# Projections and key transposes of a 32-head attention in four column tiles of 32, and a norm moved one place forward on ScalarE

### What does this kernel compute?

```python
q = x @ Wq.T                                  # x: 100 tokens x 256
kv = jnp.concatenate([context @ Wk.T, context @ Wv.T], axis=-1).reshape(b, m, 32, 8, 2)
k = kv[..., 0].transpose(0, 2, 1, 3)
v = kv[..., 1].transpose(0, 2, 1, 3)
q = _rmsnorm(q)                               # t * rsqrt(mean(t * t) + 1e-6), per head
k = _rmsnorm(k)
scores = jnp.einsum('bhnd,bhmd->bhnm', q, k) * 8 ** -0.5
attn = jax.nn.softmax(scores, axis=-1)
out = jnp.einsum('bhnm,bhmd->bhnd', attn, v)
...
x = x + out                                   # then feed-forward, and three more such pairs
```

### Which lines change?

Every matmul of the projection becomes up to four, each with 32 columns of the stationary operand (the tokens) and the 32 partitions of PSUM that belong to them. Every key transpose becomes four in the same way. The scores only get the shared helper and stay as they are. On ScalarE the norm of tile s-1 is put behind round 0 of the exponentials instead of behind round 1.

```diff
+def stripes(m):
+    return [slice(at, min(m, at + COLUMNS)) for at in range(0, m, COLUMNS)]
...
             for j, (tokens, weights) in enumerate(pairs):
-                last = nc.tensor.matmul(k.psum[0:MSZ[t], KV, :], tokens, weights, start=(j == 0), stop=(j == len(pairs) - 1))
+                for rows in stripes(MSZ[t]):
+                    last = nc.tensor.matmul(k.psum[rows, KV, :], tokens[:, rows], weights, start=(j == 0), stop=(j == len(pairs) - 1))
...
             for g in range(G0):
-                last = nc.tensor.transpose(ktp[:, g * P:g * P + MSZ[t]], flat[0:MSZ[t], g * P:(g + 1) * P],
-                                           k.ident16[0:MSZ[t], 0:MSZ[t]])
+                for rows in stripes(P):
+                    last = nc.tensor.transpose(ktp[rows, g * P:g * P + MSZ[t]], flat[0:MSZ[t], g * P + rows.start:g * P + rows.stop],
+                                               k.ident16[0:MSZ[t], 0:MSZ[t]])
...
             for g in (2 * r, 2 * r + 1):
-                for at in range(0, MSZ[t], COLUMNS):
-                    rows = slice(at, min(MSZ[t], at + COLUMNS))
+                for rows in stripes(MSZ[t]):
...
                 if r == 0 and s == 0:
                     queries.act_sums(act, (0,))
-                if r == 1 and 1 < s <= NT:
+                if r == 0 and 1 < s <= NT:
                     norm(s - 1)
```

### Where does the old version spend its time?

One profiled execution on the slowest core, in us unless ns is written; L12 is line 12 of the kernel. 1 busy time (PEld: TensorE's weight loads), 2 busy tenths in 40 slices (PEclk: granted clock), 3 DMA queues, 4 the chain that ended last, 5 costly groups with the idle time before them and its releaser, 6 DMA issues.

```text
span 646.9 us, 14087 instructions; the slowest of 8 cores (639.7 to 646.9 us)
## 1 busy us (share of the span) xinstructions
PE 604.1 (93%) x5773; PEld 456.4 (71%) x5773; DVE 434.9 (67%) x1023; ACT 320.5 (50%) x643; POOL 99.4 (15%) x132
## 2 busy tenths in 40 slices
PE   5799998999998999999999999999999999999995
PEld 3545665567996799554577776545777789998594
DVE  5798778664445366698788886987888865335315
ACT  3667676775312322576655554775555542224211
POOL 3263333110230024000000000000000002751000
PEclk9999999999999999999999999999999999999887
DMA  8930000000278616400000000000000001658100
GB/s 247 293 88 4 2 4 2 3 3 4 77 220 242 204 50 188 153 1 1 1 1 2 2 1 1 0 2 2 1 1 2 1 2 50 189 166 211 49 0 14
DMA packets 17321, 40.11 MB, mean 62 GB/s; under 512 B 1922, under 2 KB 12038, under 8 KB 17002
## 3 DMA queue, kind: packets, MB, share of 16 engines
q1 hardware_dynamic: 17258, 39.22, 20.7%
HBM read 39.01 MB, written 0.20 MB: 61 GB/s over the span
## 4 chain that ended last, share of the span: by engine, by line
PE 77%; ACT 11%; DVE 10%; issue 3%; POOL 0%; DVEq 0%; ACTq 0%; POOLq 0%
PE psum L930 11%; PE psum L1708 8%; PE psum L1649 6%; PE psum L597 6%; PE psum L937 6%; PE psum L583 5%; PE psum L553 5%; ACT g_pr L1809 5%; PE psum L1732 4%; PE psum L1718 3%; PE psum L1307 2%; PE psum L1745 2%; PE psum L1328 2%; PE psum L1668 2%; PE psum L1695 2%
## 5 line engine op out<-in xcount | busy, mean ns | idle before, releaser
L995 POOL TENSOR_TENSOR m_h<-m_hu,m_WB 128x200 f32<-128x200 f32 x56 | 37.0, 664 | 396.7 <-ACT m_WB L983 353.5
L666 ACT ACTIVATE a_pr<-psum 128x800 f32<-128x800 f32 (+1 forms) x96 | 77.2, 834 | 36.0 <-PE psum L583 33.9
L930 PE MATMUL psum<-XT,W 128*128 128x200 f32 x448 | 84.8, 334 | 0.0
L1820 ACT ACTIVATE g_pt<-psum 128x500 f16<-128x500 f32 (+1 forms) x96 | 44.4, 499 | 66.3 <-PE psum L1718 66.3
L1708 PE MATMUL psum<-g_KT,g_QT 128*100 128x512 f16 (+1 forms) x288 | 64.6, 369 | 12.3 <-ACT g_pr L1809 11.6
L930 PEld LDWEIGHTS psum<-XT,W 128*128 128x128 f32 x448 | 75.5, 190 | 0.1
L1649 PE MATMUL psum<-g_Wkv,ctx_parts 128*128 128x512 f16 (+1 forms) x288 | 68.4, 379 | 0.0
L1912 DVE TENSOR_TENSOR g_pt<-psum,g_pt 128x500 f16<-128x500 f32 (+1 forms) x96 | 51.7, 568 | 17.4 <-ACT g_pt L1820 17.3
L1900 DVE TENSOR_REDUCE g_mx<-psum 100x1 f32<-100x512 f32 (+1 forms) x96 | 58.4, 654 | 5.3 <-PE psum L1708 4.7
L1708 PEld LDWEIGHTS psum<-g_KT,g_QT 128*100 128x100 f16 x288 | 33.8, 124 | 38.4 <-ACT g_pr L1809 17.2
L1045 DVE SCALAR_TENSOR_TENSOR m_a<-m_th,psum 128x200 f32<-128x200 f32 x56 | 20.2, 361 | 55.1 <-ACT m_th L970 55.0
(11 more groups left out here) (275 smaller groups left out, 977.7 us busy)
## 6 DMA issues: line engine op xcount, KB each, us to landing
W<-in_L_W SPq DMA_DIRECT2D x28, 768.0 KB, 5.6
c_values<-in_ctx SPq DMA_DIRECT2D x4, 1280.0 KB
h_ctxT<-in_ctxT SPq DMA_DIRECT2D x2, 1444.0 KB, 12.6
g_Wq<-in_L_Wq SPq DMA_DIRECT2D x1, 2048.0 KB, 17.3
g_Wo<-in_L_Wo SPq DMA_DIRECT2D x1, 2048.0 KB, 22.8
c_values<-in_ctx SPq DMA_DIRECT2D x8, 82.0 KB
h_Wkv<-in_L_WkvT SPq DMA_DIRECT2D x1, 512.0 KB, 11.6
g_raw<-in_L_Wk SPq DMA_DIRECT2D x1, 512.0 KB, 7.1
```

What stands on the lines that cost most here:

```text
L666: nc.scalar.activation(pr[0:m, n % 2, r, :, :], k.psum[0:m, bank:bank + 2, 0:4 * S], ACT.Exp).then_inc(exp_done, 1)
L930: last = nc.tensor.matmul(k.psum[:, at + c % BUF, 0:T], weights.gate_up(first + c, n, w), k.XT[:, w, :], start=(w == 0), stop=(w == DC - 1))
L1820: last = nc.scalar.activation(hi, src, ACT.Copy)
```

### How long did it take before?

| | before |
|---|---|
| time, median of 3 runs | 648.69 us (648.56 to 649.48) |
| profiled execution, its time | 649.04 us |
| its slowest core's span | 646.9 us |
| TensorE matmuls (PE) busy | 604.1 us, 93%, 5773 instructions |
| TensorE weight loads (PEld) busy | 456.4 us, 71% |
| VectorE (DVE) busy | 434.9 us, 67% |
| ScalarE (ACT) busy | 320.5 us, 50% |
| GpSimd (POOL) busy | 99.4 us, 15% |
| granted TensorE clock, mean of the slowest core | 0.985 of full speed |

### What happened to the run time?

The edit saved 1.0% of the run time.

The changed kernel takes 641.99 us (median of 4 runs, 641.84 to 642.80) where the kernel before takes 648.95 beside it (median of 4 runs, 648.56 to 649.48): a ratio of 0.9895, 95% interval 0.9878 to 0.9912, so 7.0 us less. The forecast was 637.5, 11.2 us less, with a range of 632.5 to 643.5.

The account below looks back on a forecast made before the run. The prediction took TensorE to bound the 32-head stage: 0.6 us less a step over some 21 steps, 13 us, less 2 us for VectorE and ScalarE, gives 11 us and 637.5 us, range 632.5 to 643.5.

Parts of the forecast that it names:

- TensorE sets the pace of this stage: Steady part of the 32-head stage: TensorE's matmul work forms the chain of waits without a gap, about 5.13 us a step.
- Four column tiles run side by side: TensorE's narrow groups: four tiles overlap, so the projection takes about 1.3 us, not 1.40, and transposes 0.44, perhaps 0.5, not 0.55.
- A change of shape costs 0.18 us on the way in and 0.14 on the way out: Around full-width groups on TensorE: scores ahead take 0.52 us instead of 0.34, values behind 0.48 instead of 0.34.
- The sum: a step of about 4.5 us and 13 us in all: 32-head stage without shape switches: a step of about 4.5 us, 0.6 less, over some 21 steps 13 us.
- 2 us off: Deduction from 13 us: VectorE may hold the first half of the steps at 4.6 to 4.8 us; ScalarE has 3.9 a step.
- The norm's move has no price of its own: ScalarE: the moved norm fills idle time during the projection and keeps ScalarE from binding; no gain of its own counted.
- The strongest way to the other side: TensorE: 42 more load and matmul pairs cost more than switches; at 0.3 us more a step, near 655 us; slower: 0.06.

### Why was the prediction right in direction, and too large?

The kernel became 7.0 us faster, 641.99 us for 648.95. The main cause is that projections and transposes no longer change the operand shape on TensorE four times a step: the step of the 32-head stage fell from 5.14 to 4.66 us. In the chains of waits of the slowest cores the stage ends at 150.11 us and not at 157.50, and what follows takes the same 489 us. Of these 7.4 us, 1.7 come up to the seventh projection and 6.1 in the 17 steps from there to the last projection; 0.4 is lost behind it. Seventeen times 0.48 would be 8.2: four steps with stalls in the middle of matmul groups take 1.9 of it, and a fifth, with a pause whose cause is open, 0.3.

- **TensorE sets the pace of this stage.** Right for its steady part. The chain of waits lies on its groups before and after, and the 0.48 us of its step reached the end of the kernel but for the stalls. In the first steps it does not hold (see VectorE below).
- **Four column tiles run side by side, so narrow groups need no more array time.** Right. Twenty-four matmuls of 512 columns took 1.29 us, forecast 1.3, and 32 transposes 0.45, forecast 0.44.
- **A change of shape costs 0.18 us on the way in and 0.14 on the way out.** This is the step that failed, in its first half. The way out is right: values behind a full-width group took 0.48 us before and 0.34 in tiles. The way in was read from the scores ahead of the projection, 0.52 us and not 0.34, and those stayed at 0.52 in the changed kernel, where no full-width group follows. They wait for a bank that the exponential of round 2 of the step before still reads. With that exponential halved in the kernel before, they took 0.34 us with the full-width projection still behind them, the step fell from 5.14 to 4.96 us, and the median span of the cores with a clock of 0.98 to 0.99 from 646.0 to 642.3. The way in costs about 0.1: projection 1.40 to 1.29, transposes 0.55 to 0.45. With only the projection in tiles, or only the transposes, the step was 4.90 us, so the two changes around one group cost 0.24 us together. The Trainium skill (TensorEngine Tiling (Array Packing), Key Properties) says that a change of the tiling mode drains TensorE; the trace agrees so far as the two changes around a group cost these 0.24 us.
- **The sum: a step of about 4.5 us and 13 us in all.** Mis-sized by that term, and by the count of steps. It promised 0.6 us on each of some 21 steps, and 0.48 came on 17, less the stalls; the six steps before them gave 1.7 us together. On the chip the forecast's step exists only without the wait: the changed kernel with the exponential of round 2 halved has steps of 4.47 us, and its span is 2.6 us shorter.
- **2 us off because VectorE may hold the first half at 4.6 to 4.8, and ScalarE close to binding.** Partly right, and in size partly luck. VectorE did hold the first steps: from 27.8 to 38.6 us the chain of waits of the changed kernel is on it, and the first six steps gave 1.7 us where six times 0.48 is 2.9. From there on steps ran at 4.66 us although VectorE was busy 95% of the time from 40 to 60 us. ScalarE does bind, but not by its load, 78 to 82% busy: by the round trip from the scores of round 2 through their exponential to the same banks, which is 0.2 us longer than TensorE's work in between. That wait was in the kernel before too, so it took nothing from the change; it was only never the change's to remove. The stalls, at 1.9 us the largest loss in the steady steps, were not among the reasons for these 2 us; without the 2 us the forecast would have lain 6.5 us too low and not 4.5.
- **The norm's move has no price of its own.** Nearly right. Alone it changed the span from 646.0 to 645.7. Under the tiles it is worth 0.06 us a step (4.72 without it, 4.66 with it) and 0.8 us of span.
- **The strongest way to the other side: issuing 42 more pairs of load and matmul a step costs more than the switches save.** Not so, but there is something in it. Each half of the tiling by itself gave its 0.24 us a step, without stalls in the middle of groups in the steady steps. Together they gave steps of 4.66 us and four with stalls, 1.9 us in all. These stalls end 1.3 to 1.6 us after a packet of instructions has come, 37 times on eight cores, at 33 pairs per us against 21 before. By these times TensorE waits for its instructions there; no run changed their supply alone, and why they come late stays open.

### What carries over to other kernels?

Where narrow and full-width operands alternate on TensorE, count the changes: each pair around a group cost 0.24 us here, for 8 matmuls of 128 columns as for 6 of 512, and four tiles side by side cost no array time. Before a longer group is put down to its neighbour, look at the idle time ahead of its first weight load and at which buffer it writes: a ring of two bank pairs waits for the round trip through the consumer, here even with the consumer idle a fifth of the time. And more, shorter instructions can meet a limit only together: test both halves of such a change, not one, and set the pauses beside the packets of the instruction queue.

### What did the runs show of the hardware that was not expected?

TensorE stopped in the middle of groups that wait for nothing, for 0.3 to 0.9 us, mostly at the same instructions on all eight cores, once it issued 33 pairs of load and matmul per us on average; at 26 and 27 per us its steady steps had no such stop. The stops end 1.3 to 1.6 us after a packet of the instruction queue has come. A small operation on ScalarE between two exponentials costs less than it lasts: the norm's two operations, 0.54 us together, moved the next exponential by about 0.1 us, as most of them fell into time in which it would have waited for its scores.
